# Attention stage of a fused layer kernel: query projection packed into two full blocks, batches written out, waits of the scores split by head group

**Profile.** The page is one execution under the profiler, slowest core; times in us unless marked ns, Lnnn a source line. Parts: engine busy times, 40 slices in busy tenths (PEclk is TensorE's granted clock), DMA queues, the critical chain, the costliest instruction groups (busy, mean ns, idle before and its releaser), DMA issues. The chain is left out here.

```text
span 2196.5 us, 50486 instructions
## 1 busy us (share of the span) xinstructions
PE 2082.2 (95%) x16776; PEld 1781.6 (81%) x16776; DVE 1383.4 (63%) x2852; ACT 1118.8 (51%) x2216; POOL 961.4 (44%) x1062
## 2 busy tenths in 40 slices
PE   6999978999999999997997999999989999999997
PEld 6999965666666666664996999999978888888886
DVE  6888845566666666676553777778754444445442
ACT  6777735555555555554663333334334444544453
POOL 0000002345454545454664444544436565565653
PEclk9999989999999999998998999999999999999999
DMA  6767612112122212213995444454334444545442
GB/s 250 267 250 266 259 53 76 68 60 88 61 87 66 82 65 84 73 65 109 308 296 186 146 147 140 158 166 150 126 106 94 111 96 110 113 91 115 90 87 31
DMA packets 127221, 285.23 MB, mean 130 GB/s; under 512 B 20705, under 2 KB 58338, under 8 KB 120674
## 3 DMA queue, kind: packets, MB, share of 16 engines
q1 hardware_dynamic: 77026, 173.04, 23.0%
q0 software_dynamic: 50048, 110.14, 19.7%
HBM read 187.17 MB, written 95.42 MB: 129 GB/s over the span
## 5 line engine op out<-in xcount | busy, mean ns | idle before, releaser
L1044 DVE TENSOR_REDUCE neg_max<-ring 128x2 f32<-128x512 f32 (+1 forms) x384 | 251.1, 680 | 105.3 <-PE ring L1555 105.3
L815 POOL TENSOR_SCALAR_AFFINE_SELECT weights_diag<-weights_diag 128x512 f32<-128x512 f32 x256 | 156.6, 636 | 312.0 <-ACT weights_diag L927 311.1
L2749 POOL DMA_INDIRECT out<-eo,row_put x128 | 201.2, 1572 | 161.2 <-ACT eo L2813 136.5
L2887 DVE TENSOR_TENSOR ex_hid<-ex_up_ps,gelu 128x512 f32<-128x512 f32 x128 | 86.9, 688 | 172.7 <-ACT gelu L2797 172.7
L2797 ACT ACTIVATE gelu<-ex_gate_ps 128x512 f32<-128x512 f32 x128 | 76.2, 596 | 188.0 <-PE ex_up_ps L62 188.0
L2219 POOL DMA_INDIRECT picked_rows<-results,lo_row_now x128 | 133.8, 1045 | 56.0 <-issue 29.5
L927 ACT ACTIVATE weights_diag<-ring 128x512 f32<-128x512 f32 x256 | 138.4, 599 | 33.9 <-PE ring L1571 33.9
L60 PE MATMUL ex_down_ps<-ex_dn_lo,ex_hid_hi 128*128 128x256 f32 x512 | 144.4, 282 | 2.8 <-issue 2.8
L61 PE MATMUL ex_down_ps<-ex_dn_hi,ex_hid_lo 128*128 128x256 f32 x512 | 144.9, 283 | 0.0
L62 PE MATMUL ex_down_ps<-ex_dn_hi,ex_hid_hi 128*128 128x256 f32 x512 | 144.4, 282 | 0.0
L823 POOL DMA_INDIRECT sorted_rows<-h_sb,row_now x128 | 127.1, 993 | 33.6 <-issue 32.0
(11 more groups left out here) (392 smaller groups left out, 7734.8 us busy)
## 6 DMA issues: line engine op xcount, KB each, us to landing
ug_raw<-in_w_ug SPq DMA_DIRECT2D x32, 1028.0 KB, 4.9
dn_raw<-in_w_dn SPq DMA_DIRECT2D x32, 640.0 KB, 4.8
q_t<-sorted_rows SPq DMA_DIRECT2D x136, 128.0 KB, 3.2
moe_w<-in_expert_gu SPq DMA_DIRECT2D x16, 1024.0 KB, 4.8
results<-c0n POOLq DMA_DIRECT2D x33, 256.0 KB, 4.0
x_raw<-in_x_t SPq DMA_DIRECT2D x32, 256.0 KB, 5.0
c0n<-c SPq DMA_DIRECT2D x32, 256.0 KB, 4.0
c0r<-c SPq DMA_DIRECT2D x32, 256.0 KB
```

Of the source, the lines that this page charges most:

```text
L815: nc.gpsimd.affine_select(part, part, [[0, G], [1, P]], ALU.is_ge, 0.0, base=0, channel_multiplier=-1).then_inc(kept_done, 1)
L1044: nc.vector.tensor_reduce(out, src, AX_X, ALU.max, negate=True).then_inc(max_done, 1)
L2749: nc.gpsimd.indirect_dma_start(out=out_rows, out_offset=bass.IndirectOffsetOnAxis(ap=at, axis=0), in_=eo[c][:, n, :], in_offset=None, comp ...
L2887: nc.vector.tensor_tensor(hid[f % 2][:], up_ps[f % 2][:], gelu[f % 2][:], ALU.mult).then_inc(hid_done, 1)
```

**Starting point.**

- median of three runs: 2204.53 us (2201.89 to 2204.74)
- the profiled execution's own time: 2198.11 us
- its span in the profile: 2196.5 us
- mean granted TensorE clock: 0.981 of full speed
- PE busy: 2082.2 us, 95%
- PE weight loads busy: 1781.6 us, 81%
- DVE busy: 1383.4 us, 63%
- ACT busy: 1118.8 us, 51%
- POOL busy: 961.4 us, 44%

**Reference program.**

```python
def _gqa(x, wq, wk, wv, wo):
    B, S, C = x.shape
    n_rep = N_HEADS // N_KV_HEADS
    q = (x @ wq.T).reshape(B, S, N_HEADS, HEAD_DIM)
    k = (x @ wk.T).reshape(B, S, N_KV_HEADS, HEAD_DIM)
    v = (x @ wv.T).reshape(B, S, N_KV_HEADS, HEAD_DIM)
    k = jnp.repeat(k, n_rep, axis=2)
    v = jnp.repeat(v, n_rep, axis=2)
    scale = 1.0 / np.sqrt(HEAD_DIM).astype(np.float32)
    attn = jnp.einsum('bqhd,bkhd->bhqk', q, k) * scale
    causal = jnp.tril(jnp.ones((S, S), dtype=bool))
    attn = jnp.where(causal, attn, jnp.float32(-jnp.inf))
    attn = jax.nn.softmax(attn, axis=-1)
    out = jnp.einsum('bhqk,bkhd->bqhd', attn, v).reshape(B, S, C)
    return out @ wo.T
...
h = x + _gqa(_rmsnorm(x, attn_norm_w), wq, wk, wv, wo)
out = h + _moe(_rmsnorm(h, ffn_norm_w), gate_w, expert_w)
```

**Change tried.** The query weights are packed into two blocks of 128 output rows instead of four blocks in which half of the rows were zero: a 32-row group now holds an even head in rows 0 to 15 and an odd head in rows 16 to 31. The projection has 12 matmuls per batch instead of 24 and fills one `piece_a` once instead of twice; ScalarE alone evicts it, into the even blocks of `q_t`. Four DMAs per batch, one for each group, then copy the odd heads from rows 16 to 31 of the even blocks to rows 0 to 15 of the odd blocks, and the first score product waits for them. The shift and the row of ones move to row 16; score products contract over 16 rows and transposed ones over 17, instead of 32. The ones are loaded as a constant instead of being set by VectorE. On VectorE the small steps of the expert choice move behind the logits and between the last maxima; on ScalarE the exponential of the choice moves behind the shift. Score products wait for exponentials separately for head groups 2 and 3, and not all at their start. The loop over batches is replaced by all iterations written out.

```diff
@@ -65,11 +65,13 @@
 NH, NKV, HD = 16, 4, 16
 G = NH // NKV
 VW = NKV * HD
+HALF = 2 * HD
+QB = G // 2
 class AttentionConstants:
-    LOADS = 14
+    LOADS = 15
     HIGHS = 5 + 4 * KT
     LOWS = 2 + 4 * KT
@@ -80,12 +82,13 @@
         self.ident = sb("at_ident", [P, P])
         self.identb = sb("at_identb", [P, P], BF16)
         self.mask = sb("at_mask", [P, P])
+        self.one_rows = sb("one_rows", [P, 1])
         self.maskb = sb("maskb", [P, G, P], BF16)
         self.norm = sb("at_norm", [P, KT])
         self.norm_q = sb("at_norm_q", [P, KT])
-        self.wqk_raw = sb("wqk_raw", [P, KT, G + 1, P])
-        self.wqk_hi = sb("wqk_hi", [P, KT, G + 1, P], F32R)
-        self.wqk_lo = sb("wqk_lo", [P, KT, G + 1, P], F32R)
+        self.wqk_raw = sb("wqk_raw", [P, KT, QB + 1, P])
+        self.wqk_hi = sb("wqk_hi", [P, KT, QB + 1, P], F32R)
+        self.wqk_lo = sb("wqk_lo", [P, KT, QB + 1, P], F32R)
         self.wv_raw = sb("wv_raw", [P, KT, VW])
         self.wv = sb("wv", [P, KT, 2 * VW], F32R)
         self.wo_raw = sb("wo_raw", [P, KT, D])
...
@@ -177,7 +180,7 @@
             load_x(0, 0)
             load_x(0, 1)
-            for dst, src in ((at.wqk_raw, w_qk), (at.wv_raw, w_v), (at.wo_raw, w_o), (at.norm, norm_w), (at.ident, ident_in), (at.mask, mask_in),
+            for dst, src in ((at.wqk_raw, w_qk), (at.one_rows, one_rows), (at.wv_raw, w_v), (at.wo_raw, w_o), (at.norm, norm_w), (at.ident, ident_in), (at.mask, mask_in),
                              *zip((at.norm2, at.gate_raw, at.earlier_raw, at.iota, at.region, at.rules, at.tile_index, at.own_row), route_consts)):
                 sp.dma_start(dst[:], src).then_inc(at.const_in, 16)
             sp.wait_ge(cond_max, 6)
@@ -278,8 +281,8 @@
                 nc.scalar.activation(at.maskb[:], at.mask[:].unsqueeze(1).broadcast_to([P, G, P]), ACT.Copy).then_inc(at.w_hi_done, 1)
                 act.wait_ge(at.w_hi_done, 1)
                 for t in range(KT):
-                    nc.scalar.activation(at.wqk_hi[:, t, 0:G], at.wqk_raw[:, t, 0:G], ACT.Copy, scale=at.norm_q[:, t:t + 1]).then_inc(at.w_hi_done, 1)
-                    nc.scalar.activation(at.wqk_hi[:, t, G], at.wqk_raw[:, t, G], ACT.Copy, scale=at.norm[:, t:t + 1]).then_inc(at.w_hi_done, 1)
+                    nc.scalar.activation(at.wqk_hi[:, t, 0:QB], at.wqk_raw[:, t, 0:QB], ACT.Copy, scale=at.norm_q[:, t:t + 1]).then_inc(at.w_hi_done, 1)
+                    nc.scalar.activation(at.wqk_hi[:, t, QB], at.wqk_raw[:, t, QB], ACT.Copy, scale=at.norm[:, t:t + 1]).then_inc(at.w_hi_done, 1)
                     nc.scalar.activation(at.wv[:, t, 0:VW], at.wv_raw[:, t], ACT.Copy, scale=at.norm[:, t:t + 1]).then_inc(at.w_hi_done, 1)
                     nc.scalar.activation(at.gate[:, t, 0:EM], at.gate_raw[:, t], ACT.Copy, scale=at.norm2[:, t:t + 1]).then_inc(at.w_hi_done, 1)
                 nc.scalar.activation(at.earlier[:], at.earlier_raw[:], ACT.Copy).then_inc(at.w_hi_done, 1)
...
@@ -621,7 +625,7 @@
         stored = [sem(f"so_stored{n}") for n in range(4)]
         stored_last = sem("so_stored_last")
-        A_ORDER = (("out_proj", -2, B), ("values_q1", -1, B), ("heads_q0", -1, B), ("heads_q1", -1, B), ("q_a", 2, B), ("q_b", 2, B), ("values_q0", 0, B))
+        A_ORDER = (("out_proj", -2, B), ("values_q1", -1, B), ("heads_q0", -1, B), ("heads_q1", -1, B), ("q", 2, B), ("values_q0", 0, B))
         B_ORDER = (("shift_q0", 0, B), ("norm_t", 2, B), ("h_t", -2, B), ("kv", 2, B), ("route", -2, B + 1), ("shift_q1", 1, B), ("out_t", -1, B))
         FIRST, LAST = -3, B - 1
         LIST_A, LIST_B, MOVES = 20, 27, 39
@@ -646,11 +650,9 @@
         def pieces_ahead(order, name, i):
             names = [n for n, _, _ in order]
-            if isinstance(i[0], int):
-                at_i = 4 * i[0] + i[1]
-                whole = sum(0 <= n + off < end for n in range(FIRST, at_i) for _, off, end in order)
-                return whole + sum(0 <= at_i + off < end for _, off, end in order[:names.index(name)])
-            return times(len(order), i, pieces_ahead(order, name, (0, STEADY[0])) - STEADY[0] * len(order))
+            at_i = 4 * i[0] + i[1]
+            whole = sum(0 <= n + off < end for n in range(FIRST, at_i) for _, off, end in order)
+            return whole + sum(0 <= at_i + off < end for _, off, end in order[:names.index(name)])
         def per_a(name, i):
             return pieces_ahead(A_ORDER, name, i)
@@ -664,13 +666,8 @@
         def no_more_than(value, most):
             return min(value, most) if isinstance(value, int) else value
-        def over_batches(engine, body):
-            for n in range(FIRST, STEADY[0]):
-                body((0, n))
-            with engine.Fori(0, (STEADY[1] - STEADY[0]) // 4) as j:
-                for n in range(4):
-                    body((j, STEADY[0] + n))
-            for n in range(STEADY[1], LAST + 1):
+        def over_batches(body):
+            for n in range(FIRST, LAST + 1):
                 body((0, n))
         def is_at(i, n):
@@ -717,7 +714,13 @@
             def move_shift(b, q):
                 sp.wait_ge(b_free, per_b(f"shift_q{q}", later(b, -q)) + 1)
-                sp.dma_start(q_t[b[1] % 4][0:P:32, :, q * P:(q + 1) * P], shift[q][:]).then_inc(shift_in[q], 16)
+                sp.dma_start(q_t[b[1] % 4][HD:P:32, :, q * P:(q + 1) * P], shift[q][:]).then_inc(shift_in[q], 16)
+
+            def move_odd_heads(i):
+                n = (i[1] + 2) % 4
+                sp.wait_ge(a_free, per_a("q", i) + 1)
+                for g in range(NKV):
+                    sp.dma_start(q_t[n][32 * g:32 * g + HD, 1:G:2, :], q_t[n][32 * g + HD:32 * g + HALF, 0:G:2, :]).then_inc(odd_heads_in, 16)
             def store(b):
                 sp.wait_ge(sum_done, times(1, b, 1))
@@ -768,8 +771,10 @@
                     load_to_normalise(later(i, 4))
                 if exists(later(i, 1)):
                     move_shift(later(i, 1), 1)
-
-            over_batches(sp, body)
+                if exists(later(i, 2)):
+                    move_odd_heads(i)
+
+            over_batches(body)
             load_to_add((0, B - 1))
             for s in range(STEPS):
                 load_rows(s)
...
@@ -947,8 +952,8 @@
                 nc.scalar.activation(o_hi[:].rearrange("p k s -> p (k s)"), piece_b[:], ACT.Copy).then_inc(o_hi_done, 1)
             def keep_q(i):
-                act.wait_ge(queries_done, times(2, i, 6))
-                nc.scalar.activation(q_t[(i[1] + 2) % 4][:, 2:4, :], piece_a[:].rearrange("p (j s) -> p j s", j=2), ACT.Copy).then_inc(a_free, 1)
+                act.wait_ge(queries_done, times(1, i, 3))
+                nc.scalar.activation(q_t[(i[1] + 2) % 4][:, 0:G:2, :], piece_a[:].rearrange("p (j s) -> p j s", j=2), ACT.Copy).then_inc(a_free, 1)
             def keep_shift(i):
                 act.wait_ge(max_t_done, times(2, i, 3))
@@ -977,12 +982,12 @@
                     square_sums2(i, later(i, -2))
                 if has:
                     exps(i, 2, (0, 1))
-                if even(i) and exists(later(i, -4)):
-                    second_odds(later(i, -4))
                 if has:
                     exps(i, 2, (2, 3))
                 if exists(later(i, 1)):
                     keep_shift(i)
+                if even(i) and exists(later(i, -4)):
+                    second_odds(later(i, -4))
                 if has_next:
                     keep_q(i)
                 if exists(later(i, 3)):
...
@@ -1077,15 +1082,11 @@
             def keep_kv(i):
                 n = (i[1] + 2) % 4
                 dve.wait_ge(kv_done, times(1, i, 3))
-                nc.vector.tensor_scalar(k_t[n][:], piece_b[:, 0:S], one_rows[:], None, ALU.add)
+                nc.vector.tensor_scalar(k_t[n][:], piece_b[:, 0:S], at.one_rows[:], None, ALU.add)
                 both = piece_b[:, S:512].rearrange("p (t a g d) -> p t g d a", t=TT, a=2, g=NKV)
                 for t in range(TT):
                     part = nc.vector.tensor_reduce(v[n][:, t, :, 0:HD], both[:, t], AX_X, ALU.add)
                 part.then_inc(b_free, 1)
-
-            def keep_q(i):
-                dve.wait_ge(queries_done, times(2, i, 5))
-                nc.vector.tensor_copy(q_t[(i[1] + 2) % 4][:, 0:2, :], piece_a[:].rearrange("p (j s) -> p j s", j=2)).then_inc(a_free, 1)
             def mean_squares(b):
                 dve.wait_ge(ssq_done, times(2, b, 2))
@@ -1394,10 +1395,6 @@
                     maxima(s, 1, 1)
                 if has_next:
                     keep_kv(i)
-                if picks:
-                    scaled_gap(m_pick)
-                if has_next:
-                    keep_q(i)
                 if has_scores:
                     maxima(s, 1, 2)
                     maxima(s, 1, 3)
@@ -1406,23 +1403,24 @@
                 if has_h:
                     keep_logits(i)
                 if picks:
-                    odds_and_one(m_pick)
+                    scaled_gap(m_pick)
                 if has_scores:
                     maxima(s, 2, 0)
```

(87 more changed lines are left out.)

**Outcome.** Faster: a run takes 1.7% less time than it did.

The changed kernel takes 2165.95 us, the median of four runs (2162.41 to 2170.83), where the kernel before takes 2203.9 us in the same comparison. The ratio is 0.9831, with a 95% interval of 0.981 to 0.9851: 38 us less. It lies inside the forecast range, 11 us above the forecast of 2155. The profiled execution took 2170.83 us, its span is 2169.2 us and its mean granted TensorE clock 0.967; it is the longest of the four.

The account below looks back on a forecast made before the run. TensorE was taken to set the attention stage's pace (busy 83.57 of 85.60 us). Savings of 45 us, up to 6 and most of 6.0, about 55 at best, less 6 for transfers, led to 2155 us, range 2141 to 2176.

Parts of the forecast that it names:

- The price of a matmul: Query matmuls on TensorE: starts 0.12 us apart, so twelve fewer save 1.4 us per batch, 45 us over 32 batches.
- The written-out loop: Looped batches: with one query eviction fewer on VectorE, removes most of TensorE's four waits for a maximum, 6.0 us in all.
- The wait split by head group: Second score product: its 0.20 us wait for the exponentials goes, up to 6 us over the stage.
- The transfers of the odd heads: Four DMAs between query eviction and next iteration's first score product: just in time, small loss in some batches, 6 us off.
- That a product over 16 or 17 rows costs what one over 32 costs: Products on TensorE: one over 16 or 17 rows should last as one over 32, so no time was set for it.
- The strongest way to the other side: Four transfers landing over 1.7 us too late in every batch eat the whole gain: some 2210 us; chance of slower 0.03.

**Why the kernel gained 38 us and not the 49 forecast.**

**The main cause of the gain** is the matmuls taken off TensorE, which sets the pace of the attention stage: it is busy 97.6% of a steady stretch before the change and 99.2% after. Leaving out 12 of 24 query matmuls per batch in the kernel before, and nothing else, gave 2164 us, ratio 0.9833 (0.9815 to 0.985), 38 us less. That the whole change also gives 38 us is a coincidence: what it gains beyond the matmuls, it loses again. **The main cause of the shortfall** is the granted TensorE clock: score products over fewer rows cost 11 to 12 us by it, and the transfers of the odd heads 8 to 9 us by waits and by the clock behind them.

**The price of a matmul: right.** The forecast took the distance between the starts of two, 0.12 us, and not the 0.28 us that one lasts. Twelve are 1.4 us per batch; the iterations became 1.5 us shorter in the changed kernel and 1.4 with the matmuls alone. By the duration it would have been 3.4 us and over 100 us in all.

**The written-out loop: right, and a little more than forecast.** Together with one query eviction fewer on VectorE it was forecast to take away most of 6 us of waiting for maxima. Writing the loop out alone gave 8 us (ratio 0.9969, 0.9959 to 0.998), with VectorE's work left as it was.

**The wait split by head group: mis-sized.** It was put at up to 6 us over the stage. Steady iterations of the changed kernel are 0.1 us shorter than those with half of the query matmuls alone, some 3 us over 32 batches. That this comes from the score product that no longer waits 0.20 us for exponentials was read from the trace only and not tried alone; other small parts of the change may have a share.

**The transfers of the odd heads: right in the steady part, mis-sized at the start.** The forecast expected them to land just in time, with a small loss in some batches, and set 6 us against them. In the steady part they cost nothing: the last is issued by 622.3 us, and the product that needs them starts at 624.9 us without a wait for them. They cost at the start of the stage, where nothing else covers them: 4.9 us of waiting for the transfers of the first batch, and 2.9 us more for a shift. That shift is issued behind eight clearing stores and five weight loads, and the four new issues (2.6 us of the queue) stand ahead of these and delay them all. With the granted clock that follows such waits, the changed kernel with its transfers left out gains 45.9 us over the kernel before, 8 us more (2156 us); with 32 rows in both kernels it is 9 us more. So the 6 us were near the cost by luck: they were meant for the steady batches, where nothing was lost.

**That a product over 16 or 17 rows costs what one over 32 costs: the step that failed.** For the product alone it holds: at full clock the transposed score matmul over 17 rows has a median of 640 ns, that over 32 rows 638 ns. The Trainium skill, "TensorE: Matmul & The Clock Gate", section "Why this matters for your kernels", says in the same sense that a single matmul over 32 rows takes the time of one over 128; for 17 against 32 rows the trace agrees. But the granted clock does not stay the same. Score products over 17 rows instead of 32 in the kernel before, with the same matmuls in the same order behind the same semaphores, made it 17.5 us slower (ratio 1.0075, 1.0058 to 1.0092), with a mean granted clock of 0.968 to 0.970 in its four runs instead of 0.979 to 0.983. In the changed kernel, giving the 32 rows back took off 11 us (2155 us). The traces show two levels of the clock, 1.0 (2.4 GHz) and 0.5 (1.2 GHz); query matmuls start 0.12 us apart at the first and 0.21 us at the second.

The same place shows it best. Some 30 us into the stage both changed kernels, with 17 rows and with 32, have four waits of 0.6 to 0.9 us within 10 us, and both run at 1.00 up to the last of them. With 16 and 17 rows the clock then falls to 0.5 for 17 us, in which PE is busy 98% of the time; with 32 rows it stays at 1.00. The pair without transfers does the same: 17 us at the lower clock with 16 and 17 rows, none with 32. Fewer rows do it together with fewer matmuls: in the kernel before, 17 rows alone or half of the query matmuls alone gave 3 us there, both together 20. Behind a longer wait for a shift, 7 and 8 us, the clock is low for 27 us with fewer rows and for 10 us with 32. The very first stretch at the lower clock, 31 and 34 us, is not shorter with 32 rows. The Trainium skill, "TensorE: Matmul & The Clock Gate", section "What's actually happening", says that "the default state is throttled, and activity releases the throttle"; in the runs here the rows in use have a share in that, as a busy PE alone did not bring the clock back.

**The shortfall adds up.** The forecast's sum was about 55 us at best (45 for matmuls, up to 6 for the split wait, most of 6 for the maxima; 57 with all taken whole), of which 6 were taken off for transfers. With 32 rows and without transfers the changed kernel gained 58 us over the kernel before, 2145 us against 2203.5. With the transfers alone it gained 49, with fewer rows alone 46, with both 38. The strongest way to the other side, transfers landing late in every batch, did not come about at all.

**What stays open:** why the clock, once low, stays so for that long, how the cost of rows depends on their number (only 16 or 17 against 32 were tried), and how it depends on the number of matmuls beside them. Each kernel has one trace, so the lengths of single stretches are those of one execution. The added rows met zeros of the keys (one row met a one), so whether it is their number or their contents was not separated. The kernel with half of the query matmuls and 17 rows spread over 31 us from one execution to the next, and why is open too.

**What to carry to other kernels.**

Price a matmul taken off by the distance between starts, in the steady part, and then look at the first and last iterations by themselves: there a new wait, or a new entry ahead of bulk loads in an issuing queue, costs its own length and often a stretch at half the clock behind it. Comparing the start times of one and the same instruction, iteration by iteration, shows at once where a gain is made and where it is given back. Rows of zeros in a small product may be worth keeping: they cost no time of their own here, and cutting them cost 11 to 17 us.

**What the runs showed of the hardware.**

- Contracting the score products over 17 rows of each 32-row group instead of 32 left their durations as they were (640 and 638 ns at full clock) and lowered the mean granted clock from 0.979 to 0.983 down to 0.968 to 0.970, for 17.5 us.
- A busy PE can stay at the lower clock: with 16 and 17 rows it was busy 17.67 of 18.00 us at a granted clock of 0.53, where the same kernel with 32 rows had 1.00.
- The steady part is not touched by that: iterations without a wait take 21.3 to 21.5 us with either number of rows. It shows behind waits, even one of 1.8 us at a pass of the loop (0.96 instead of 1.00 from 600 to 640 us).
- Four small transfers inside the on-chip buffer take SyncE's queue 2.6 us, about 0.65 us each, against 0.4 us for a load of 256 KB. In the steady part such a transfer lands 2.0 us after the start of its issue in the median.
